# Gathering both rows of an edge plainly and adding them on VectorE, with the counting passes dealt 1 and 2 over two edge stages

**Profiler page.** How to read it: one execution, slowest core, us unless ns; L and a number is a source line. 1 busy time by engine, 2 the same in 40 slices (tenths; PEclk the granted TensorE clock), 3 DMA queues, 4 the chain that set the end, 5 groups by cost and what they waited for, 6 DMA issues and landing times. The chain is left out here.

```text
span 4515.9 us, 45671 instructions
## 1 busy us (share of the span) xinstructions
PE 3199.2 (71%) x13813; PEld 1975.8 (44%) x13923; DVE 1721.1 (38%) x3297; ACT 1276.7 (28%) x2024; POOL 1422.5 (32%) x1270
## 2 busy tenths in 40 slices
PE   1877666665756655655458766888887998969995
PEld 0433333334533323332255633486454554545663
DVE  2355555555534444445534634173211001121111
ACT  0266556654222222322103401172112410000000
POOL 0277777760046666666012400140100000000001
PEclk7988889996876666666668987899897998979998
DMA  6488888874268888887252102001103511025532
GB/s 265 113 156 159 170 167 158 158 144 172 80 170 174 166 172 169 178 178 154 96 161 96 39 18 79 18 27 67 44 5 127 181 45 43 21 113 198 217 118 73
DMA packets 176512, 552.41 MB, mean 122 GB/s; under 512 B 44322, under 2 KB 46754, under 8 KB 170628
## 3 DMA queue, kind: packets, MB, share of 16 engines
q0 software_dynamic: 87344, 275.66, 30.0%
q1 hardware_dynamic: 89044, 275.08, 17.4%
HBM read 560.02 MB, written 61.41 MB: 138 GB/s over the span
## 5 line engine op out<-in xcount | busy, mean ns | idle before, releaser
L792 PE MATMUL psum<-from_hot,to_hot 128*128 128x512 bf16 x2290 | 882.2, 474 | 530.0 <-DVE from_hot L738 526.2
L792 PEld LDWEIGHTS psum<-from_hot,to_hot 128*128 128x128 bf16 x2400 | 279.5, 116 | 1108.7 <-issue 783.8
L794 PE MATMUL psum<-from_hot,to_hot 128*128 128x128 bf16 x2400 | 611.9, 255 | 116.2 <-DVE from_hot L738 94.4
L779 ACT ACTIVATE to_hot<-distance,ones 128x640 bf16<-128x640 f16 x480 | 397.3, 828 | 909.6 <-PE psum L794 904.1
L550 PE MATMUL psum<-weights,HT 128*128 128x384 f32 (+7 forms) x1800 | 567.6, 477 | 74.7 <-DVEq L574 59.4
L742 DVE SCALAR_TENSOR_TENSOR work<-both,low 128x768 f32<-128x768 f32 x320 | 306.6, 958 | 776.2 <-DMA both<-to_rows,rows_of 776.1
L702 POOL DMA_INDIRECT both<-to_rows,rows_of x320 | 515.1, 1610 | 105.0 <-issue 93.5
L550 PEld LDWEIGHTS psum<-weights,HT 128*128 128x128 f32 x1800 | 338.3, 202 | 302.3 <-issue 113.9
L776 ACT ACTIVATE distance<-iota,minus_to 128x640 f16<-128x640 f16 x480 | 389.9, 812 | 228.0 <-PEq L513 228.0
L711 POOL DMA_INDIRECT grid<-score,rows_of x320 | 324.8, 1015 | 291.2 <-DMA grid<-score,rows_of 197.7
L887 POOL TENSOR_SCALAR sum_t<-broad,scores 128x640 f32<-128x640 f32 x95 | 180.9, 1912 | 737.4 <-POOLq L1425 634.8
(11 more groups left out here) (352 smaller groups left out, 3666.5 us busy)
## 6 DMA issues: line engine op xcount, KB each, us to landing
gate<-in_L_ffn_w_gate SPq DMA_DIRECT2D x18, 2304.0 KB, 9.0
up<-in_L_ffn_w_up SPq DMA_DIRECT2D x18, 2304.0 KB, 14.0
down<-in_L_ffn_w_down SPq DMA_DIRECT2D x18, 2304.0 KB, 19.0
wl<-in_L_ffn_Wl SPq DMA_DIRECT2D x16, 1536.0 KB, 7.1
weights<-in_L_gnn_W SPq DMA_DIRECT2D x8, 2304.0 KB
log_t<-log_counts SPq DMA_DIRECT2D x50, 320.0 KB, 3.3
weights_turned<-in_L_gnn_W_turned SPq DMA_DIRECT2D x36, 384.0 KB
grid<-zeros SPq DMA_DIRECT2D x4, 3200.0 KB, 27.2
```

What stands on the lines that cost most here:

```text
L779: nc.scalar.activation(to_hot[:, j % HOTS], distance[:, j % 2], ACT.Relu, bias=m.ones[:, 0:1], scale=-1.0).then_inc(to_ready.sem, 1)
L792: nc.tensor.matmul(wide(t), rows, from_hot[:, slot, 0:512], start=first, stop=last)
L794: ins = nc.tensor.matmul(narrow(t), rows, from_hot[:, slot, 512:NP], start=first and t % 4 == 0, stop=last and t % 4 == 3 or last and t == ...
```

**Old kernel.**

| what | value |
|---|---|
| median time of 3 runs | 4508.87 us |
| span of the profiled execution | 4515.9 us |
| busy: PE, DVE, ACT, POOL | 71%, 38%, 28%, 32% of the span |
| first and last start of a counting product | 188.6 and 2134.8 us |
| 190 to 610 us: DMA share, GB/s, granted TensorE clock | 0.83, 168, 0.85 |
| 610 to 1020 us | 0.80, 158, 0.90 |
| 1300 to 1700 us | 0.84, 176, 0.65 |
| 1700 to 2136 us | 0.83, 170, 0.63 |
| starts of successive 512-column matmuls at 301 us (a 128-column one between them) | 0.27 us apart |
| the same at 307 us | 0.53 us apart |
| the rectified product on VectorE, the reduce, the last addition, one one-hot | 958, 953, 169, 401 ns (190 to 1000 us) |
| small merging products on TensorE, 1300 to 2130 us | 111.2 us busy |

**Computes.**

```python
def gatv2(x, src, dst, Ws, bs, Wd, bd, attn):
    H, D = attn.shape
    fs = (x @ Ws + bs).reshape(-1, H, D)
    fd = (x @ Wd + bd).reshape(-1, H, D)
    e = jax.nn.leaky_relu(fs[src] + fd[dst], 0.2)
    logits = jnp.einsum('ehd,hd->eh', e, attn)
    m = jax.ops.segment_max(logits, dst, num_segments=N)
    ex = jnp.exp(logits - m[dst])
    denom = jax.ops.segment_sum(ex, dst, num_segments=N)
    alpha = ex / denom[dst]
    out = jax.ops.segment_sum(alpha[:, :, None] * fs[src], dst, num_segments=N)
    return jax.nn.elu(out)
```

**Change tried.** Both gathers of a tile become plain ones into two buffers, `source_rows` and `target_rows`, issued one after the other, and VectorE adds them. In the one-headed stage the reduce is folded into the instruction before it. VectorE's last addition for a tile is issued after the next tile's product. The 8-headed stage now has one counting pass (all edges), and the one-headed stage two (types 1 and 2), after which type 0 is got by subtraction, with three stores in place of two. Two buffers of counts lie in memory that is free at that time.

```diff
--- before.py
+++ after.py
@@ -50,6 +50,15 @@
         instruction.then_inc(self.counter.sem, 1)
         self.k += 1
         self.engine.wait_ge(self.counter.sem, self.first + self.k)
+
+    def mark(self, instruction):
+
+        instruction.then_inc(self.counter.sem, 1)
+        self.k += 1
+        return self.first + self.k
+
+    def await_(self, value):
+        self.engine.wait_ge(self.counter.sem, value)
 
@@ -628,7 +637,7 @@
             placed.close(J)
 
 
-def edge_scores(nc, m, coef, heads, grid, passes, saves, vectors):
+def edge_scores(nc, m, coef, heads, grid, passes, saves, vectors, spare):
 
 
 
@@ -642,10 +651,12 @@
     with ExitStack() as ctx:
         sb = scratch(nc, m, ctx)
         low = sb("low", [P, D], F32)
+        summed = sb("summed", [P, 2, W], F32)
         work = sb("work", [P, 2, D], F32)
         params = m.c["params"]
         rows_of = sb("rows_of", [P, 2, 3, U], U32)
-        both = sb("both", [P, U, W], F32)
+        source_rows = sb("source_rows", [P, U, W], F32)
+        target_rows = sb("target_rows", [P, U, W], F32)
         score = sb("score", [P, U, heads], F32)
         part = sb("part", [P, 2, heads], F32)
         C = len(passes)
@@ -654,8 +665,8 @@
         to_hot = sb("to_hot", [P, HOTS, NP], BF16)
         from_hot = sb("from_hot", [P, HOTS, NP], BF16)
         counts = sb("counts", [P, T, NP], F32)
-        counts2 = sb("counts2", [P, T, NP], F32) if C == 2 else None
-        rest = sb("rest", [P, 2, T, NP], F32) if C == 1 else None
+        counts2 = m.HT[:, 0:T]
+        rest = spare[:, :, 0:NP]
         far, counts_out = m.c["distance_step"], m.c["counts_out"]
         merger = Merger(nc, m, sb, vectors)
         landed = [m.c[f"pair_{j}"] for j in range(U)]
@@ -664,7 +675,7 @@
         to_ready, from_ready, hots_used, counted, emptied = (
             m.c[k] for k in ("targets_ready", "sources_ready", "onehots_used", "counts_final", "counts_saved"))
         TURNS = ET // U
-        ADD, SCATTER = 2, 5
+        SCATTER = 5
 
         def wide(t):
             return m.psum[:, t, :]
@@ -691,18 +702,10 @@
                         after(copied, copied.at(i + 1))
                     for j in range(U):
                         if not last:
-
-                            nc.gpsimd.indirect_dma_start(
-                                out=both[:, j], out_offset=None, in_=from_dram,
-                                in_offset=bass.IndirectOffsetOnAxis(ap=rows_of[:, parity, 0, j:j + 1], axis=0)).then_inc(landed[j].sem, 16)
-                        same = j >= ADD
-                        if same and not last or not same and not first:
-                            k, q, of = (j - ADD) % U, parity if same else 1 - parity, i if same else i - 1
-                            after(landed[k], landed[k].at(32 * of + 16))
-                            nc.gpsimd.indirect_dma_start(
-                                out=both[:, k], out_offset=None, in_=to_dram,
-                                in_offset=bass.IndirectOffsetOnAxis(ap=rows_of[:, q, 1, k:k + 1], axis=0),
-                                compute_op=ALU.add).then_inc(landed[k].sem, 16)
+                            for to, table, column in ((source_rows, from_dram, 0), (target_rows, to_dram, 1)):
+                                nc.gpsimd.indirect_dma_start(
+                                    out=to[:, j], out_offset=None, in_=table,
+                                    in_offset=bass.IndirectOffsetOnAxis(ap=rows_of[:, parity, column, j:j + 1], axis=0)).then_inc(landed[j].sem, 16)
                         same = j >= SCATTER
                         if same and not last or not same and not first:
                             k, q, n = (j - SCATTER) % U, parity if same else 1 - parity, i * U + j - SCATTER
@@ -728,8 +731,13 @@
 
                 def turns(start, end, n_pass):
 
-                    with steps.loop(start, end, 2 * U) as i:
+                    with steps.loop(start, end, (3 if heads > 1 else 2) * U) as i:
+                        reduced = None
                         for j in range(U):
+                            z, w = summed[:, j % 2], work[:, j % 2]
+                            dve.wait_ge(landed[j].sem, landed[j].at(32 * i + 32))
+                            dve.wait_ge(scored.sem, scored.at(U * i + j - 1))
+                            added = steps.mark(nc.vector.tensor_tensor(z, source_rows[:, j], target_rows[:, j], ALU.add))
                             for c in range(C):
 
                                 q = C * (U * i + j) + c
@@ -737,12 +745,23 @@
                                 dve.wait_ge(hots_used.sem, hots_used.at(q - HOTS + 1))
                                 nc.vector.tensor_scalar(from_hot[:, (C * j + c) % HOTS], m.iota16[:], m.counted[:, passes[n_pass], bass.ds(tile, 1)],
                                                         None, ALU.is_equal).then_inc(from_ready.sem, 1)
-                            dve.wait_ge(landed[j].sem, landed[j].at(32 * i + 32))
-
-                            steps.then(nc.vector.scalar_tensor_tensor(work[:, j % 2], both[:, j, 0:D], 0.0, low[:], ALU.max, ALU.mult))
-                            steps.then(nc.vector.tensor_reduce(part[:, j % 2], work[:, j % 2].rearrange("p (h c) -> p h c", h=heads),
-                                                               AX_X, ALU.add))
-                            nc.vector.tensor_tensor(score[:, j], part[:, j % 2], both[:, j, D:W], ALU.add).then_inc(scored.sem, 1)
+                            steps.await_(added)
+                            if heads > 1:
+                                weighed = steps.mark(nc.vector.scalar_tensor_tensor(w, z[:, 0:D], 0.0, low[:], ALU.max, ALU.mult))
+                            else:
+                                weighed = steps.mark(nc.vector.scalar_tensor_tensor(w, z[:, 0:D], 0.0, low[:], ALU.max, ALU.mult, accum_out=part[:, j % 2]))
+                            if j:
+                                finish(j - 1, reduced)
+                            reduced = weighed
+                            if heads > 1:
+                                steps.await_(weighed)
+                                reduced = steps.mark(nc.vector.tensor_reduce(part[:, j % 2], w.rearrange("p (h c) -> p h c", h=heads),
+                                                                             AX_X, ALU.add))
+                        finish(U - 1, reduced)
+
+                def finish(j, reduced):
+                    steps.await_(reduced)
+                    nc.vector.tensor_tensor(score[:, j], part[:, j % 2], summed[:, j % 2, D:W], ALU.add).then_inc(scored.sem, 1)
 
                 steps.then(nc.vector.tensor_scalar(low[:], coef[:], 0.8, None, ALU.mult))
 
@@ -756,12 +775,12 @@
                     turns(k * TURNS // C, (k + 1) * TURNS // C, k)
                     save_counts(k, (counts, counts2)[k])
                 merger.empty_bank(dve)
-                if C == 1:
-
-                    dve.wait_ge(params.sem, params.at(32))
-                    dve.wait_ge(emptied.sem, emptied.at(1))
-                    steps.then(nc.vector.tensor_tensor(rest[:, 0], rest[:, 0], rest[:, 1], ALU.subtract))
-                    nc.vector.tensor_tensor(rest[:, 0], rest[:, 0], counts[:], ALU.subtract).then_inc(emptied.sem, 1)
+                if C == 2:
+
+                    dve.wait_ge(params.sem, params.at(16))
+                    dve.wait_ge(emptied.sem, emptied.at(2))
+                    steps.then(nc.vector.tensor_tensor(rest, rest, counts[:], ALU.subtract))
+                    nc.vector.tensor_tensor(rest, rest, counts2, ALU.subtract).then_inc(emptied.sem, 1)
                 steps.done()
 
             @block.scalar
@@ -820,23 +839,22 @@
             @block.sync
             def _(sp):
                 rows = lambda k: m.counts[k].rearrange("(t p) s -> p t s", p=P)
-                if C == 1:
-                    sp.dma_start(rest[:, 0], rows(3)).then_inc(params.sem, 16)
-                    sp.dma_start(rest[:, 1], rows(0)).then_inc(params.sem, 16)
+                if C == 2:
+                    sp.dma_start(rest, rows(3)).then_inc(params.sem, 16)
                 merger.load(sp)
                 for k, to in enumerate(saves):
                     sp.wait_ge(emptied.sem, emptied.at(k + 1))
-                    sp.dma_start(rows(to), (rest[:, 0] if C == 1 else counts2[:]) if k else counts[:]).then_inc(counts_out.sem, 16)
+                    sp.dma_start(rows(to), (counts[:], counts2, rest)[k]).then_inc(counts_out.sem, 16)
                 sp.wait_ge(counts_out.sem, counts_out.at(16 * len(saves)))
...
@@ -1127,8 +1145,8 @@
                     projection.run(m.HT)
                 grid = m.grid if heads == 8 else m.grid1
 
-                passes, saves = ((0, 1), (3, 0)) if layer == 0 else ((2,), (1, 2))
-                edge_scores(nc, m, coef, heads, grid, passes, saves, score_vectors(g, f"edges_{layer + 1}"))
+                passes, saves = ((0,), (3,)) if layer == 0 else ((1, 2), (0, 1, 2))
```

(7 more changed lines are left out.)

**Predicted.** GpSimd's queue with the transfers it issues was taken to set the pace in both edge-score stages. Savings of 140 and 125 us, less some 5 us for a store and subtraction, gave -260 us: 4250 us, range 4160 to 4390.

**After the run.** Change in run time: -4.7%.

The changed kernel takes 4293.9 us (median of 4 runs, 4286.5 to 4302.0) against 4509.8 us beside it: a ratio of 0.953, 95% interval 0.951 to 0.955, or 216 us less.

The account below looks back on a forecast made before the run.

Parts of the forecast that it names:

- GpSimd's queue sets the pace: Both edge-score stages: GpSimd's queue and the transfers it issues set the pace, 5.2 to 5.3 us per tile before the change.
- 0.6 us of issue saved per tile: GpSimd, both edge-score stages: an accumulating gather's issue costs 1.61 us, a plain one's 0.99, so 0.6 us less per tile.
- Some 0.7 us per tile off the transfer queue: DMA software queue, 4.0 us per tile: plain gathers land after 4.2 us, accumulating after 6.3; estimated 0.7 us less.
- GpSimd's wait for the previous scatter: GpSimd after the change: 0.4 us per tile of waiting for scatters, within its 4.3 us per tile.
- The dropped wait between the two gathers: Each tile of both edge-score stages: the second gather's wait for the first goes; no size given.
- VectorE has room for the addition (0.96 us): VectorE, with the added 0.96 us addition, needs 3.5 us per tile in the first stage, 2.9 in the second: no limit.
- 4.3 us per tile and 140 us in the 8-headed stage: First edge-score stage, 160 tiles: GpSimd's issues, gaps and scatter waits make 4.3 us per tile, saving 0.9 us each, 140 us.
- 4.5 us per tile and 125 us in the one-headed stage: Second edge-score stage: two products per tile, 2.7 us on TensorE at full clock; 4.5 us per tile with clock dips, saving 125 us.
- the allowance for the clock: Second edge-score stage: 0.2 us per tile for dips of TensorE's clock, on top of GpSimd's 4.3 us.
- 5 us for a third store and a subtraction: Cost of the third store and a subtraction: some 5 us added.
- The other way out: Plain gathers no faster in the queue, half-clock TensorE making second-stage tiles 5.6 us: about 4560 us; slower had chance 0.04.

**Why the prediction was right, and where it was off.**

The forecast was 4250 us, 260 us less, between 4160 and 4390; 4293.9 us was measured, 216 us less.

The main cause is the price of an accumulating gather in GpSimd's own instruction stream. Issuing one took 1.61 us and issuing a plain one 1.02 to 1.03 us, 320 times, on the engine that hardly waits for another: of the 4.31 us that a tile of the 8-headed stage takes after the change, 4.00 us are GpSimd's issues and the gaps between its own instructions. Putting the accumulating flag back alone made the changed kernel 240 us slower (4534.2 us), all of the gain; putting it back on rows of half the length, with the transfer queue only 57% busy, still cost 179 us.

- *GpSimd's queue sets the pace.* Right. One small copy on GpSimd per tile, with no transfer, cost 328 us. With a quarter of the gathered bytes taken away the kernel took as long as with them (4286.9 us), where a pace set by the transfers asked for some 220 us less; there GpSimd's idle time fell by 0.23 us per tile, and its issues grew by 0.25 us.
- *0.6 us of issue saved per tile.* Right: 0.57 us measured in one stage, 0.59 in the other. The Trainium skill, "Perfetto Trace Analysis", section "DMA Instruction — SWDGE (GPSIMD)", says that such an instruction's end in the profile is when the last descriptor has been written, not when data has moved. The trace agrees: issues end after 0.95 to 1.6 us, rows land 4 to 6 us after.
- *Some 0.7 us per tile off the transfer queue.* It was 1.25 us (4.0 to 2.8 us). It shows in GpSimd's wait for the previous scatter, put at 0.4 us per tile without a working: that fell from 0.48 to 0.24 us in the 8-headed stage and from 0.69 to 0.42 us in the other, some 80 us in all. Putting the accumulating flag back cost 60 us more with full rows than with half ones (240 against 179 us).
- *The dropped wait between the two gathers* was counted as removed and given no price of its own, rightly: with the accumulation back but no such wait, the kernel was 32 us slower than the kernel before.
- *VectorE has room for the addition (0.96 us).* Right for its own time: it waited 186 and 290 us for rows. But GpSimd's issues became longer where they met the addition (last section), which the sum left out.
- *4.3 us per tile and 140 us in the 8-headed stage.* The tile took 4.31 us. The saving was 125 us because the stage had run at 5.10 us per tile, by the starts of VectorE's product, not 5.2. (The forecast's 0.9 x 160 is 144, which it rounded to 140.)
- *4.5 us per tile and 125 us in the one-headed stage.* This is the mis-sized term: 4.62 us and 100 us. It was made of 4.3 us of GpSimd's time and 0.2 us for dips of TensorE's clock. The clock stood at 0.88, and VectorE waited for TensorE 37 us in the stage, nearly all of it at one place. GpSimd's time was the part that was too small: the three issues took 3.15 us in place of 3.0, and the idle time before them 1.46 us in place of 1.3. That the allowance for the clock covered two thirds of this is luck. In the idle time is one long wait: early in the stage, a merging product on TensorE waited 26.9 us for its weights, which kept VectorE from its one-hots and stopped GpSimd for 13.3 us. With the old deal, one counting product per tile there, the same product waited 7.9 us and GpSimd 0.3 us for VectorE. The stage before had run at 5.25 us, not 5.3.
- *5 us for a third store and a subtraction.* What follows the last tile grew by 4 us.
- *The other way out,* a queue no faster with plain gathers and a TensorE at half clock, did not come: the transfer queue's share fell from 75% to 59%, and the clock in that stage went from 0.63 and 0.65 in its two halves to 0.88 and 0.89. The new deal of the counting passes is itself neutral: with the old one the kernel takes 4294.2 us.

**What to carry to other kernels.**

Where GpSimd issues many indirect transfers, look at what its idle time waits for before looking at bytes: if little of it is a wait for a transfer or an engine, as here (0.3 of 4.31 us), the price of each issue counts. Accumulating in the DMA is not free of compute cost; here a gather with it cost 0.6 us more to issue, and VectorE, which waited for rows over a quarter of the time, had the 0.96 us for the addition. To find out which of the two a queue is short of, take away bytes in one run and add instructions in another, and see whether an unchanged time hides two changes.

**What was not expected.**

Some of GpSimd's issues are much longer than the rest of their kind. Sorted by what VectorE was doing at the moment of the start, all those more than 0.3 us over their usual length, in both stages before and after the change, began while an instruction of VectorE with two tensors as input (the addition, or the product) was running. In the 8-headed stage of the changed kernel (200 to 880 us), by how much of such an instruction was left:

```
issue            begun outside one          up to 0.15 us left         more left
target gather    129, mean 0.949, 0 long      5, mean 0.945, 0 long    22, mean 1.475, 19 long
source gather    151, mean 0.974, 0 long      1, mean 0.970, 0 long     4, mean 1.499,  4 long
scatter           30, mean 1.045, 0 long    117, mean 1.000, 0 long     8, mean 1.678,  8 long
```

With more than 0.5 us left, 27 of 27 were long. In the one-headed stage it was 23 of 25, and the two others began within 0.05 us of the start of the instruction. A long issue ends at a fixed time after VectorE's instruction, however much of that was left: 0.81 to 0.82 us for the target gathers of both stages, 0.87 to 0.88 us for the scatters. The reduce, just as long (0.95 us) but with one tensor as input, does nothing of the kind: 70 issues of the 8-headed stage began in it with over 0.5 us left, and the longest took 1.00 us. One meeting with the product, VectorE and then GpSimd (start, us, operation), in the kernel whose target gathers bring rows of half the length:

```profile
505.45 0.37 DVE L748 TENSOR_SCALAR from_hot<-iota,counted 128x640 bf16<-128x640 f16 x1
505.74 0.95 DVE L752 SCALAR_TENSOR_TENSOR work<-summed,low 128x768 f32<-128x768 f32 x1
```

```profile
505.78 1.79 POOL L716 DMA_INDIRECT grid<-score,rows_of  x1 [0.30 <-issue]
```

The scatter began 0.04 us after the product, which ended at 506.69, and ended 0.88 us later; alone it takes 1.00 us. So the issue waits for the end of VectorE's instruction and then does nearly all of its work. The Trainium skill, "SBUF — State Buffer", section "Who interferes with whom", has VectorE instructions with two SBUF inputs contend with GpSimd instructions that read SBUF, and the order of issue decide which of the two is blocked. By that rule an issue, which reads its row numbers from SBUF, would be held, and the times agree. The same section tells of a probe in which `tensor_tensor` did not stall a DMA; here it did: 17 of the 19 long target gathers above met the addition.

The excess of the issues begun inside, over the usual length, is 11 us in the two stages of the kernel before (one two-input instruction per tile; 7 and 4 us) and 50 us after (two per tile; 19 and 31 us). So the added addition, and the product at its new place, made the issues some 40 us longer in all. That is the most that it can have taken from the gain: where GpSimd would have waited for a scatter behind a long issue, the length costs nothing, and the 8-headed stage took the 4.3 us of the forecast in spite of its part. In the kernel with half rows the excess is 59 us in the 8-headed stage alone, which is where the shorter idle time of GpSimd went, and 70 us when VectorE also made the one-hots ahead of its wait for the rows. That this did not help fits, as the one-hots read one tensor. What the held issues cost in time is not shown, as no run took the two-input instructions away.

Not settled in full: why the kernel with the accumulation put back is 32 us slower than the kernel before (12 us in the two profiled executions). Its 8-headed stage ran at 5.05 us per tile against 5.10, its one-headed at 5.42 against 5.25, 27 us more. In the latter, the merging product waited 36.9 us for its weights, and GpSimd stood for 18.7 us behind VectorE, where the kernel before had no such stop; what made the rest no run shows.
